# Another timetable for the six local layers of an eight-core transformer kernel, and a second buffer for the key and query sums

## The chip, the cores and the metric

The kernel runs on one Trainium2 chip, on all 8 cores (two dies of four). Each core computes one of the 8 sequences of the batch and exchanges nothing with the others. The time is the device time of the slowest core in microseconds (us). Engines: PE (TensorE), ACT (ScalarE), DVE (VectorE), POOL (GpSimd), and SP, which here only issues DMAs. Each engine works its own instruction list strictly in the written order and waits at semaphores.

## The reference

Input is `x` (8, 256, 128) and a context of the same shape. Four blocks of cross attention and feed-forward follow each other, each added through a tanh gate. The change touches only the feed-forward place of block 0, which is itself a small transformer of six layers:

```
for i in range(DEPTH):                       # 6 layers
    x = attn_layer(shift_tokens(x), Wqkv[i], q_scale[i], k_scale[i], Wo[i]) + x
    x = ffn_layer(shift_tokens(x), ln_g[i], ln_b[i], W1[i], b1[i], W2[i], b2[i]) + x
# attn_layer: qkv = x @ Wqkv; 16 heads of 64; q, k = l2norm(q) * qs, l2norm(k) * ksc;
#   rotary embedding of q and k; local attention: windows of 32 tokens, each looks at
#   itself and the window before it; softmax; @ Wo
# ffn_layer: layernorm, W1 to 2 x 341, a * gelu(gate), W2
```

Everything is float32; the 256 tokens of a core depend on earlier ones only through the look back of one window and the shift by one token.

## The kernel before

The 256 tokens of a core are two tiles of 128, the 16 heads are four groups of four heads. One **step** N is one group of one tile of one layer: `N = 8*d + 4*tile + n`, 48 steps in all. One **unit** u = 2*d + tile is a tile of a layer; after its four steps come its feed-forward operations. In this text the steps of a layer are called by their place: g0 to g3 are the four steps of tile 0, g4 to g7 those of tile 1.

Each step is the same row of small operations, written as functions per engine:

- PE `project` (L1229) makes queries and keys in PSUM. DVE `rope` (L1467, L1470 twice) multiplies them by cosine and sine tables into two SBUF tiles; ACT `square` (L1353) squares the raw ones; POOL `rotate` (L1438) adds the two tiles of rope.
- DVE `sum_squares` (L1476, L1478), ACT `norms` (L1367, L1369), and DVE `refine` (L1484, L1486, L1488) make the inverse norms. DVE `normalise_queries` (L1494) and POOL `normalise_keys` (L1445) apply them.
- PE `turn` (L1246) transposes, ACT `copy_turned` (L1374) copies out, PE `rows` (L1258, L1264) makes the scores, DVE `minima` (L1498), ACT `exps` (L1382, four of them), DVE `reciprocals` (L1504). DVE `scale_probs` (L1510) and POOL `normalise_probs` (L1450) scale one half of the probabilities each.
- PE `turn_probs` (L1277), ACT `copy_probs` (L1389), PE `sum_values` (L1294), ACT `copy_out` (L1394), PE `project_back` (L1308). Beside it run PE `values` (L1238) and ACT `copy_values` (L1360); for tile 1 SP gathers 128 value rows by DMA.
- Per unit: DVE `add_attention` (L1518), PE `center`, ACT `ffn_square`, PE `mean_square`, ACT `inverse_root` (L1403, L1405), DVE `scale_shift` (L1528, L1531), PE `pairs` (L1332), ACT `gelus` (a table load L1408, three L1412, a table load back L1414), DVE `gates` (L1538, three), PE `down` (L1340), DVE `update` (L1548, two). `update` of a unit writes the token tile from which `project` of the same tile of the next layer reads, so it must come before that.

The order of each engine's list is not written by hand. `TIMETABLE` gives every operation eight due times (one per step of a layer) or two (one per unit), `LAYER_TIME` is added per layer, and `in_order` sorts each engine's operations by due time:

```
due = [(d * LAYER_TIME + time, name, d * len(TIMETABLE[name]) + i)
       for name in names for d in range(DEPTH) for i, time in enumerate(TIMETABLE[name])]
```

The due times are no times of the chip; only the order that comes of them counts. Nearly all tiles between engines have two buffers (index `N % 2`); the array `sums` of `sum_squares` had one.

## Time and profile before

| | us |
|---|---|
| median of 3 runs (530.18 to 532.07) | 531.41 |
| the profiled execution's own time | 534.11 |
| its span on core 3, the slowest | 532.3 |
| spans of the other cores | 518.4 to 525.3 |
| local layers on core 3, from the first `rope` to the last `update` | 65.2 to 375.9 |
| DVE busy over the span | 344.1 (65%) |
| ACT busy over the span | 338.7 (64%) |
| PE busy over the span | 432.1 (81%) |

A PE row is busy while its matmuls are in the pipeline, so that share is high even where PE waits for others. The local layers take 311 of the 532 us. The six layers repeat the same pattern; the five intervals between the `update`s of tile 0 are alike. In the rows below that give busy time by stretch, the columns are: the stretch and its length, then busy us (and number of instructions) of PE, PE's weight loads, DVE, ACT and POOL, then the granted clock of PE as a share of full, the share of the DMA engines, and GB/s. In timelines the first two numbers are start and length in us, and in brackets stands how long the engine was idle before and for whom.

### The profile page before, as it was taken

To read this page: it belongs to the slowest core of one execution; us is meant where nothing else is said; L and a number is where in the kernel's file an instruction comes from. 1 tells how busy PE (TensorE), PEld (TensorE's weight loads), DVE (VectorE), ACT (ScalarE), POOL (GpSimd) and SP (SyncE) were. 2 spreads that over 40 slices of the span, in tenths; PEclk is the share of its full clock that TensorE was granted. 3 is DMA by queue.
4 is the path that set the end of the run, shared out by engine and by line. 5 is a ranking of instruction groups with operands and counts; after the bars stand their busy time and mean duration, and the time that the engine had idled before them with its cause. 6 is when DMAs were issued, how large, how long until landed. Compare 5 with 4: busy or idle time off the path is not lost. (4 is left out here: it accounts for less than half of the span.)

```text
span 532.3 us, 12267 instructions; the slowest of 8 cores (518.4 to 532.3 us)
## 1 busy us (share of the span) xinstructions
PE 432.1 (81%) x4404; PEld 286.4 (54%) x4404; DVE 344.1 (65%) x900; ACT 338.7 (64%) x989; POOL 150.1 (28%) x176
## 2 busy tenths in 40 slices
PE   8796178998989898898989898877699669966960
PEld 4375035656565556566565656565347546743730
DVE  2653378788878887978888888841263545364632
ACT  1563158888887988888888878873324443564630
POOL 1000145643555364536535463520000000000000
PEclk9797669999999999999999999985699995889975
DMA  5994000000060043006001600100000000000000
GB/s 142 288 312 158 1 1 10 23 12 1 24 217 5 2 138 108 1 12 223 13 2 36 208 2 2 31 11 1 1 1 1 2 0 1 2 2 1 2 1 10
DMA packets 9227, 26.75 MB, mean 50 GB/s; under 512 B 1872, under 2 KB 5712, under 8 KB 8272
## 3 DMA queue, kind: packets, MB, share of 16 engines
q1 hardware_dynamic: 8592, 25.02, 15.0%
q10 hardware_dynamic: 576, 0.96, 0.7%
q8 instruction: 36, 0.59, 0.4%
q14 instruction: 23, 0.19, 0.1%
HBM read 22.69 MB, written 0.13 MB: 43 GB/s over the span
## 5 line engine op out<-in xcount | busy, mean ns | idle before, releaser
L1382 ACT ACTIVATE scratch<-banks,l_mn 128x128 f32<-128x128 f32 x192 | 67.7, 371 | 0.3 <-DVE l_mn L1498 0.3
L1438 POOL TENSOR_TENSOR scratch<-scratch 128x512 f32<-128x512 f32 x48 | 60.9, 1270 | 17.3 <-DVE scratch L1470 17.3
L1229 PE MATMUL banks<-l_wa,l_y 128*128 128x512 f32 x96 | 51.9, 623 | 15.5 <-ACT scratch L1353 9.4
L1445 POOL TENSOR_TENSOR scratch<-scratch,l_rn 128x256 f32<-128x256 f32 x48 | 38.2, 796 | 91.1 <-DVE l_rn L1488 91.1
L1450 POOL TENSOR_TENSOR scratch<-scratch,l_rs 128x256 f32<-128x256 f32 x48 | 40.2, 837 | 42.0 <-DVE l_rs L1504 42.0
L756 DVE TENSOR_REDUCE x_mrow<-banks 128x2 f32<-128x512 f32 x64 | 40.6, 685 | 12.1 <-PE banks L630 11.7
L740 ACT ACTIVATE scratch<-banks 128x512 f32<-128x512 f32 x48 | 24.8, 602 | 29.1 <-PE banks L648 15.3
L1476 DVE TENSOR_REDUCE l_sums<-scratch 128x8 f32<-128x512 f32 x48 | 32.8, 683 | 15.9 <-ACT scratch L1353 15.9
L1246 PE MATMUL banks<-cf,scratch 128*128 128x128 f32 x192 | 31.7, 288 | 13.3 <-POOL scratch L1445 7.7
L1382 ACT ACTIVATION_READ_ACCUMULATOR scratch<-banks,l_mn 128x1 f32 x192 | 40.6, 212 | 0.0
L1467 DVE TENSOR_TENSOR scratch<-banks,l_tab 128x512 f32<-128x512 f32 x48 | 33.0, 687 | 11.2 <-POOL l_tab L1431 9.2
L748 POOL TENSOR_SCALAR x<-x,gbo 128x256 f32<-128x256 f32 x2 | 1.9, 932 | 124.8 <-DVE gbo L791 124.8
L351 ACT ACT_TABLE_LOAD x9 | 11.5, 1283 | 39.5 <-PEq L598 26.0
L1470 DVE TENSOR_TENSOR scratch<-banks,l_tab 128x256 f32<-128x256 f32 x96 | 35.7, 413 | 0.0
L1294 PEld LDWEIGHTS banks<-scratch 128*64 128x64 f32 x384 | 20.1, 139 | 27.4 <-ACT scratch L1389 25.9
L1510 DVE TENSOR_TENSOR scratch<-scratch,l_rs 128x256 f32<-128x256 f32 x48 | 33.4, 697 | 1.6
L1374 ACT ACTIVATE l_qkt<-banks 128x512 f32<-128x512 f32 x48 | 28.7, 598 | 8.9 <-PE banks L1246 6.6
L1498 DVE TENSOR_REDUCE l_mn<-banks 128x4 f32<-128x512 f32 x48 | 32.7, 680 | 2.1 <-PE banks L1264 1.9
L1353 ACT ACTIVATE scratch<-banks 128x512 f32<-128x512 f32 x48 | 28.3, 589 | 9.0 <-DVE scratch L1470 9.0
L1246 PEld LDWEIGHTS banks<-cf,scratch 128*128 128x128 f32 x192 | 20.5, 142 | 24.0 <-POOL scratch L1445 17.0
L148 PE MATMUL banks<-warm 128*128 128x512 bf16 x96 | 30.6, 452 | 3.1 <-ACT x_keys_r L478 2.0
L1238 PE MATMUL banks<-l_wa,l_y 128*128 128x256 f32 x96 | 31.2, 407 | 2.2 <-ACT l_o L1394 1.2
(207 smaller groups left out, 978.6 us busy)
## 6 DMA issues: line engine op xcount, KB each, us to landing
l_wa<-in_wa SPq DMA_DIRECT2D x6, 1536.0 KB, 9.4
l_wf<-in_wf SPq DMA_DIRECT2D x6, 580.5 KB, 8.3
l_wa<-in_wa SPq DMA_DIRECT2D x6, 512.0 KB, 10.5
w<-in_w SPq DMA_DIRECT2D x1, 2752.0 KB, 13.4
l_vm<-scratch SPq DMA_DIRECT2D x24, 96.0 KB, 2.1
l_qkscale<-in_qkscale SPq DMA_DIRECT2D x1, 768.0 KB, 17.2
l_vm<-scratch SPq DMA_DIRECT2D x24, 32.0 KB, 1.9
cf<-in_cf ACTq DMA_DIRECT2D x1, 448.0 KB, 9.4
```

What stands on the lines that cost most here:

```text
L756: dve.tensor_reduce(maxima.row[:, n, at:at + P + 16 + 1:P + 16], halves(bank_of("R", r)), AX.X, ALU.max, negate=True).then_inc(read.sem, 1)
L1229: pe.matmul(qk_bank, t.y[:, tile * P:(tile + 1) * P], weights(d)[:, n * BANK:(n + 1) * BANK], start=True, stop=True).then_inc(projected, 1)
L1246: mm = pe.transpose(t_bank[:, c * P:(c + 1) * P], t.qk[:, N % 2, c * P:(c + 1) * P], g.f("ident"))
L1382: ins = act.activation(t.pr[:, N % 2, x, :], r_bank[hh][:, c * P:(c + 1) * P], ACT.Exp, scale=-1.0, bias=t.mn[:, N % 2, x:x + 1], accum_ou ...
L1438: pool.tensor_tensor(qk, ta, tb, ALU.add).then_inc(rotated, 1)
L1445: pool.tensor_tensor(k, k, t.rn[:, N % 2, 4:].unsqueeze(2).broadcast_to([P, 4, LHD]), ALU.mult).then_inc(k_normed, 1)
L1450: pool.tensor_tensor(p, p, t.rs[:, N % 2, 0:2].unsqueeze(2).broadcast_to([P, 2, P]), ALU.mult).then_inc(p_normed, 1)
L1467: dve.tensor_tensor(ta, src, cos, ALU.mult)
L1470: ins = dve.tensor_tensor(tb[:, :, :, ROTATE[1 - half]], src[:, :, :, ROTATE[half]], sin[:, :, :, ROTATE[half]], ALU.mult)
L1476: dve.tensor_reduce(t.sums[:, :, 0], t.sq[:, N % 2, :].rearrange("p (h k) -> p h k", k=LHD), AX.X, ALU.add).then_inc(sq_reduced, 1)
L1498: dve.tensor_reduce(t.mn[:, N % 2, :].rearrange("p (h c) -> p h c", h=2), g.ps[:, 2:4, 0:SEQ].rearrange("p h (c k) -> p h c k", c=2), AX.X ...
L1510: dve.tensor_tensor(p, p, t.rs[:, N % 2, 2:4].unsqueeze(2).broadcast_to([P, 2, P]), ALU.mult).then_inc(p_scaled, 1)
```

## The change

The table of due times is replaced, and with it the order of all engines' lists within and between neighbouring steps. `sums` becomes two buffers, and `sum_squares` gets a wait for the second sum of the step two before. No operation is added or removed. The order of the POOL table building and of the DMA issues moves too.

```diff
-LAYER_TIME = 310
+LAYER_TIME = 940
 TIMETABLE = {
...
-    "normalise_queries": (478, 498, 553, 594, 647, 661, 704, 737),
+    "normalise_queries": (225, 344, 426, 525, 647, 701, 868, 957),
...
-        self.sums, self.n2 = sb("l_sums", [P, 8, 2], F32), sb("l_n2", [P, 2, 8], F32)
+        self.sums, self.n2 = sb("l_sums", [P, 2, 8, 2], F32), sb("l_n2", [P, 2, 8], F32)
...
                 dve.wait_ge(squared, N + 1)
-                dve.tensor_reduce(t.sums[:, :, 0], t.sq[:, N % 2, :].rearrange("p (h k) -> p h k", k=LHD), AX.X, ALU.add).then_inc(sq_reduced, 1)
+                after(dve, n2_ready, N - 1)
+                dve.tensor_reduce(t.sums[:, N % 2, :, 0], t.sq[:, N % 2, :].rearrange("p (h k) -> p h k", k=LHD), AX.X, ALU.add).then_inc(sq_reduced, 1)
                 dve.wait_ge(sq_reduced, N + 1)
-                dve.tensor_reduce(t.n2[:, N % 2, :], t.sums[:, :, :], AX.X, ALU.max).then_inc(n2_ready, 1)
+                dve.tensor_reduce(t.n2[:, N % 2, :], t.sums[:, N % 2, :, :], AX.X, ALU.max).then_inc(n2_ready, 1)
```

The diff shifts all later lines by one: L1476 of before is L1477 in the changed kernel, and so on.

**First place: DVE, one step in the middle of tile 1, between two ropes.** In the kernel before, from a rope to the next:

```order
L1467 TENSOR_TENSOR scratch<-banks,l_tab 128x512
L1470 TENSOR_TENSOR scratch<-banks,l_tab 128x8x32 x2
L1504 RECIPROCAL l_rs<-l_ps 128x4
L1510 TENSOR_TENSOR scratch<-scratch,l_rs 128x256
L1476 TENSOR_REDUCE l_sums<-scratch 128x8
L1478 TENSOR_REDUCE l_n<-l_sums 128x8
L1498 TENSOR_REDUCE l_mn<-banks 128x4
L1484 SCALAR_TENSOR_TENSOR l_nw<-l_rn 128x8
L1486 TENSOR_TENSOR l_nw<-l_nw,l_n 128x8
L1488 SCALAR_TENSOR_TENSOR l_rn<-l_nw,l_rn 128x8
L1494 TENSOR_TENSOR scratch<-scratch,l_rn 128x256
L1467 TENSOR_TENSOR scratch<-banks,l_tab 128x512
```

In the changed kernel, after the rope of g5:

```order
L1467 TENSOR_TENSOR scratch<-banks,l_tab 128x512
L1470 TENSOR_TENSOR scratch<-banks,l_tab 128x8x32 x2
L1505 RECIPROCAL l_rs<-l_ps 128x4
L1485 SCALAR_TENSOR_TENSOR l_nw<-l_rn 128x8
L1487 TENSOR_TENSOR l_nw<-l_nw,l_n 128x8
L1489 SCALAR_TENSOR_TENSOR l_rn<-l_nw,l_rn 128x8
L1499 TENSOR_REDUCE l_mn<-banks 128x4
L1495 TENSOR_TENSOR scratch<-scratch,l_rn 128x256
L1511 TENSOR_TENSOR scratch<-scratch,l_rs 128x256
L1477 TENSOR_REDUCE l_sums<-scratch 128x8
L1479 TENSOR_REDUCE l_n<-l_sums 128x8
L1467 TENSOR_TENSOR scratch<-banks,l_tab 128x512
```

Before, the three small operations of `refine` stood behind the sum of the same step; now they belong to the step before that sum, and stand ahead of it. `normalise_queries` and `scale_probs` now stand next to each other.

**Second place: POOL, the same stretch of tile 1.** Before, a step's share of the probabilities (L1450) came ahead of the next rotate (L1438):

```order
L1438 TENSOR_TENSOR scratch<-scratch 128x512
L1445 TENSOR_TENSOR scratch<-scratch,l_rn 128x256
L1450 TENSOR_TENSOR scratch<-scratch,l_rs 128x256
L1438 TENSOR_TENSOR scratch<-scratch 128x512
L1445 TENSOR_TENSOR scratch<-scratch,l_rn 128x256
```

It still does in most of tile 1, but two steps behind its rotate instead of one, and at the turn to the next layer two of them stand together:

```order
L1438 TENSOR_TENSOR scratch<-scratch 128x512
L1450 TENSOR_TENSOR scratch<-scratch,l_rs 128x256
L1445 TENSOR_TENSOR scratch<-scratch,l_rn 128x256
L1450 TENSOR_TENSOR scratch<-scratch,l_rs 128x256 x2
L1431 TENSOR_TENSOR l_tab<-cf,l_qkscale 128x2x64 x4
L1438 TENSOR_TENSOR scratch<-scratch 128x512
```

What moved is that the reciprocals that release L1450 are of older steps, so that L1450 is free to start right behind L1445.

**Third place: ACT, feed-forward of tile 0, which runs beside steps of tile 1.** Before:

```order
L1398 ACTIVATE f_sq<-banks 128x128
L1389 ACTIVATE scratch<-banks 128x512
L1374 ACTIVATE l_qkt<-banks 128x512
L1403 ACTIVATE f_rs<-banks,cf 128x128
L1405 ACTIVATE f_rs<-f_rs 128x128
L1353 ACTIVATE scratch<-banks 128x512
L1394 ACTIVATE l_o<-banks 128x256
L1408 ACT_TABLE_LOAD
L1412 ACTIVATE f_gl<-banks,l_wf 128x128 x3
L1414 ACT_TABLE_LOAD
```

In the changed kernel:

```order
L1398 ACTIVATE f_sq<-banks 128x128
L1374 ACTIVATE l_qkt<-banks 128x512
L1403 ACTIVATE f_rs<-banks,cf 128x128
L1405 ACTIVATE f_rs<-f_rs 128x128
L1394 ACTIVATE l_o<-banks 128x256
L1389 ACTIVATE scratch<-banks 128x512
L1374 ACTIVATE l_qkt<-banks 128x512
L1382 ACTIVATE scratch,l_ps<-banks,l_mn 128x128 x4
L1408 ACT_TABLE_LOAD
L1412 ACTIVATE f_gl<-banks,l_wf 128x128 x3
L1414 ACT_TABLE_LOAD
```

Between the inverse root and the table load of the gelu there now stand two copies of attention operands, another copy of turned queries and keys, and the exponentials of g6.

## Rows read from the trace of the kernel before

**Rows 1.** Busy time by engine in one layer and in the tail, core 3.

```profile
108.24:156.84 48.60, 43.35 (x446) 29.28 (x445) 40.99 (x115) 41.18 (x137) 24.34 (x28) 1.00 0.21 68
...
354.00:381.00 27.00, 18.90 (x109) 14.01 (x110) 5.33 (x15) 10.04 (x24) 1.60 (x2) 0.51 0.01 2
```

**Rows 2.** DVE timeline of one step of tile 1: start, length, instruction, idle before.

```profile
163.56 0.68 DVE L1467 TENSOR_TENSOR scratch<-banks,l_tab 128x512 f32<-128x512 f32 x1
...
165.02 0.42 DVE L1510 TENSOR_TENSOR scratch<-scratch,l_rs 128x256 f32<-128x256 f32 x1
...
165.98 0.69 DVE L1476 TENSOR_REDUCE l_sums<-scratch 128x8 f32<-128x512 f32 x1 [0.54 <-ACT scratch L1353]
...
166.79 0.68 DVE L1498 TENSOR_REDUCE l_mn<-banks 128x4 f32<-128x512 f32 x1
...
167.48 0.17 DVE L1484 SCALAR_TENSOR_TENSOR l_nw<-l_rn 128x8 f32<-128x8 f32 x1
...
168.08 0.42 DVE L1494 TENSOR_TENSOR scratch<-scratch,l_rn 128x256 f32<-128x256 f32 x1
...
168.43 0.68 DVE L1467 TENSOR_TENSOR scratch<-banks,l_tab 128x512 f32<-128x512 f32 x1
```

**Rows 3.** DVE timeline: first rope, a layer between tile-0 updates, last tile-0 update.

```profile
65.16 0.69 DVE L1467 TENSOR_TENSOR scratch<-banks,l_tab 128x512 f32<-128x512 f32 x1 [9.22 <-POOL l_tab L1431]
...
108.24 0.72 DVE L1548 SCALAR_TENSOR_TENSOR l_y<-banks,l_wf,l_mid 64x128 f32<-64x128 f32 x2 [0.43 <-PE banks L1340]
...
110.19 0.69 DVE L1467 TENSOR_TENSOR scratch<-banks,l_tab 128x512 f32<-128x512 f32 x1 [0.18 <-PE banks L1229]
...
134.94 0.69 DVE L1467 TENSOR_TENSOR scratch<-banks,l_tab 128x512 f32<-128x512 f32 x1 [0.15 <-PE banks L1229]
...
156.84 0.72 DVE L1548 SCALAR_TENSOR_TENSOR l_y<-banks,l_wf,l_mid 64x128 f32<-64x128 f32 x2 [0.43 <-PE banks L1340]
...
350.91 0.72 DVE L1548 SCALAR_TENSOR_TENSOR l_y<-banks,l_wf,l_mid 64x128 f32<-64x128 f32 x2 [0.43 <-PE banks L1340]
```

**Rows 4.** Timeline of all engines around one rotate of tile 0.

```profile
169.85 1.27 POOL L1438 TENSOR_TENSOR scratch<-scratch 128x512 f32<-128x512 f32 x1 [0.87 <-DVE scratch L1470]
169.89 1.51 DVE L1510 TENSOR_TENSOR scratch<-scratch,l_rs 128x256 f32<-128x256 f32 x1
...
171.08 0.79 POOL L1450 TENSOR_TENSOR scratch<-scratch,l_rs 128x256 f32<-128x256 f32 x1
```

**Rows 5.** All executions of L1510: shortest, median, longest ns.

```profile
L1510 DVE TENSOR_TENSOR scratch<-scratch,l_rs x48: 424/425/1519, 76.6 to 359.5; 128x256 f32<-128x256 f32 x48
```

**Rows 6.** DVE and ACT timelines of one feed-forward.

```profile
99.97 0.59 DVE L1518 TENSOR_TENSOR l_mid<-banks,l_y 64x128 f32<-64x128 f32 x2
...
103.64 0.34 DVE L1528 SCALAR_TENSOR_TENSOR f_xn<-banks,l_wf,f_rs 128x128 f32<-128x128 f32 x1
...
104.57 1.28 ACT L1408 ACT_TABLE_LOAD   x1
...
106.34 0.87 DVE L1538 SCALAR_TENSOR_TENSOR f_h<-banks,l_wf,f_gl 128x128 f32<-128x128 f32 x3 [1.24 <-ACT f_gl L1412]
```

**Rows 7.** The page's costliest groups: busy us, mean ns of one, idle before.

```profile
L1382 ACT ACTIVATE scratch<-banks,l_mn 128x128 f32<-128x128 f32 x192 | 67.7, 371 | 0.3 <-DVE l_mn L1498 0.3
...
L1229 PE MATMUL banks<-l_wa,l_y 128*128 128x512 f32 x96 | 51.9, 623 | 15.5 <-ACT scratch L1353 9.4
...
L1246 PE MATMUL banks<-cf,scratch 128*128 128x128 f32 x192 | 31.7, 288 | 13.3 <-POOL scratch L1445 7.7
...
L1374 ACT ACTIVATE l_qkt<-banks 128x512 f32<-128x512 f32 x48 | 28.7, 598 | 8.9 <-PE banks L1246 6.6
```

**Rows 8.** DVE timeline of the last unit.

```profile
359.27 0.18 DVE L1504 RECIPROCAL l_rs<-l_ps 128x4 f32<-128x4 f32 x1 [2.37 <-ACT scratch L1382]
...
365.40 0.59 DVE L1518 TENSOR_TENSOR l_mid<-banks,l_y 64x128 f32<-64x128 f32 x2 [5.49 <-PE banks L1308]
...
375.14 0.72 DVE L1548 SCALAR_TENSOR_TENSOR l_y<-banks,l_wf,l_mid 64x128 f32<-64x128 f32 x2 [1.74 <-PE banks L1340]
```

More of the change, by code:

```diff
@@ L1034 @@
 ROTATE = (slice(0, LHD // 2), slice(LHD // 2, LHD))
-LAYER_TIME = 310
+LAYER_TIME = 940
 TIMETABLE = {
-    "reload_wo": (0, 967),
-    "gather": (366, 413, 714, 761, 538, 615, 770, 843),
-    "rope": (432, 479, 502, 556, 594, 648, 672, 703),
-    "project": (447, 463, 492, 524, 594, 633, 675, 707),
-    "square": (449, 504, 541, 560, 621, 641, 685, 716),
-    "copy_values": (450, 513, 550, 582, 622, 642, 691, 742),
-    "values": (456, 472, 493, 576, 614, 645, 688, 722),
-    "sum_squares": (460, 483, 536, 571, 601, 652, 682, 717),
-    "norms": (463, 513, 546, 595, 626, 644, 691, 733),
-    "refine": (466, 495, 549, 592, 639, 659, 697, 734),
-    "turn": (470, 493, 539, 604, 641, 686, 722, 763),
-    "rows": (473, 516, 563, 630, 649, 691, 737, 769),
-    "normalise_queries": (478, 498, 553, 594, 647, 661, 704, 737),
-    "minima": (491, 543, 573, 609, 654, 689, 730, 776),
-    "copy_turned": (503, 541, 559, 618, 634, 683, 719, 757),
-    "reciprocals": (513, 558, 600, 651, 673, 707, 751, 791),
-    "scale_probs": (519, 558, 601, 652, 675, 710, 753, 791),
-    "turn_probs": (526, 589, 630, 662, 692, 751, 771, 789),
-    "rotate": (529, 550, 551, 591, 624, 644, 752, 780),
-    "normalise_keys": (533, 551, 582, 604, 632, 691, 759, 800),
-    "exps": (538, 554, 601, 627, 668, 703, 747, 782),
-    "sum_values": (557, 596, 641, 680, 712, 759, 780, 803),
-    "copy_probs": (559, 600, 627, 665, 697, 739, 774, 844),
-    "copy_out": (561, 608, 633, 671, 705, 748, 793, 851),
-    "project_back": (569, 614, 679, 699, 726, 789, 822, 832),
-    "normalise_probs": (581, 596, 605, 632, 712, 759, 806, 844),
-    "add_attention": (697, 860),
-    "ffn_square": (703, 866),
-    "inverse_root": (708, 870),
-    "center": (712, 838),
-    "mean_square": (713, 854),
-    "make_tables": (714, 549),
-    "scale_shift": (714, 876),
-    "gelus": (723, 876),
-    "gates": (725, 883),
-    "pairs": (729, 878),
-    "update": (731, 890),
-    "down": (745, 891),
-    "reload_ffn": (945, 1088),
-    "reload_qkv": (1089, 951),
@@ new lines @@
+    "gather": (-221, -141, -73, -14, 249, 329, 397, 456),
+    "make_tables": (0, 1),
+    "rotate": (79, 167, 233, 253, 411, 631, 699, 769),
+    "normalise_keys": (129, 224, 250, 298, 536, 681, 755, 787),
+    "rope": (129, 159, 261, 396, 470, 556, 659, 746),
+    "sum_squares": (155, 260, 303, 464, 526, 650, 769, 775),
+    "copy_values": (194, 261, 527, 582, 670, 735, 776, 837),
+    "square": (202, 252, 343, 440, 550, 647, 709, 770),
+    "refine": (214, 267, 368, 489, 619, 681, 863, 888),
@@ new lines @@
+    "project": (216, 359, 429, 557, 617, 683, 773, 852),
+    "norms": (219, 281, 407, 513, 623, 693, 778, 801),
+    "normalise_queries": (225, 344, 426, 525, 647, 701, 868, 957),
+    "normalise_probs": (252, 310, 549, 689, 745, 786, 885, 933),
+    "values": (252, 427, 658, 680, 762, 846, 875, 956),
+    "copy_turned": (303, 430, 488, 622, 679, 759, 903, 959),
+    "minima": (342, 439, 496, 641, 682, 834, 970, 1030),
+    "reciprocals": (423, 485, 576, 683, 761, 922, 979, 1056),
+    "exps": (425, 496, 606, 677, 746, 834, 1032, 1054),
@@ new lines @@
+    "reload_qkv": (-24, 446),
+    "scale_probs": (455, 546, 649, 712, 866, 944, 1031, 1066),
+    "turn": (473, 573, 609, 684, 778, 858, 988, 1073),
+    "rows": (538, 575, 660, 718, 818, 880, 1037, 1095),
+    "copy_probs": (561, 658, 729, 771, 893, 949, 1126, 1151),
+    "copy_out": (638, 708, 751, 817, 930, 1096, 1155, 1167),
+    "turn_probs": (644, 703, 813, 868, 968, 1062, 1152, 1201),
+    "sum_values": (691, 798, 854, 887, 1034, 1149, 1225, 1318),
+    "reload_wo": (280, 750),
+    "project_back": (763, 883, 896, 932, 1089, 1165, 1346, 1365),
@@ L1080 @@
+    "add_attention": (872, 1164),
+    "ffn_square": (901, 1220),
+    "inverse_root": (924, 1270),
+    "scale_shift": (951, 1222),
+    "reload_ffn": (493, 963),
+    "center": (970, 1390),
+    "gates": (992, 1364),
+    "mean_square": (1018, 1462),
+    "update": (1036, 1386),
+    "gelus": (1045, 1374),
+    "pairs": (1081, 1505),
+    "down": (1109, 1526),
 }
```

2 lines of the change are left out of this document (1 added, 1 removed).

## The prediction, made before the changed kernel was run

> **What bounds the kernel now.** I read busy time by stage first. In one layer of 48.6 us DVE is busy 41.0 and ACT 41.2, both short of full by 15%, and PE's clock is full [rows 1]. So neither engine's work sets the layer; the order does. The timeline of one step of tile 1 shows how: rope at 163.56, the next at 168.43, a cycle of 4.87 us [rows 2]. On DVE it is rope and reciprocals 1.46 (163.56 to 165.02), `scale_probs` 0.42 (some 0.34 until the next can start), an idle 0.54 until ACT has squared, the sums 0.81 (165.98 to 166.79), minima 0.69, `refine` 0.60, `normalise_queries` 0.35. Work is 4.25, the wait is the rest. The loop is rope, square, sums, norms, refine, rope, closed by the order of the list and not by data.
>
> There is a second loss. In two steps of tile 0 per layer `scale_probs` takes 1.51 instead of 0.42 us: 12 of its 48 executions, as a mean of 697 over a median of 425 also gives; POOL's rotate started 0.04 before it, and DVE ended 0.28 after the rotate did [rows 4, 5]. POOL's next operation was dispatched at 171.08, before the rotate ended, and yet ran only after the waiting DVE one (0.79 instead of 0.6 or so). So an operation of DVE with two SBUF inputs and one of POOL exclude each other, the one that started first has the right, and of two that wait the older is served. Rope, minima, sums and the gates, with one input in PSUM or one input in all, show no such long ones.
>
> The feed-forward of a unit is a chain of its own: `add_attention` 99.97, `scale_shift` 103.64, the table load 104.57, gates 106.34, update 108.24 [rows 3, 6], so 8.3 us, in which DVE also stands idle 1.24 for the gelu. Layers repeat every 48.6 (update of tile 0 at 108.24 and 156.84): 26.7 of them from that update to the first rope of tile 1 (134.94), 21.9 from there to the next update [rows 3].
>
> **What the new order does.** No work is added, so each half of the layer is summed along what ends last. Let 0 be the update of tile 0.
>
> *First half, update to first rope of tile 1.* Update to g0's rope 1.95, as now (108.24 to 110.19 [rows 3]). The list then has sums g0 and rope g1 directly behind: rope 1.34, square 0.6 (like the copy L1374, same size), project 1.1 (51.9 us over 48) [rows 7], with gaps 3.15, so rope g1 at about 5.2. Then refine g0, add_attention of the old tile 1, normalise g0, sums g1 fill DVE until rope g2 at 8.8. Its end is 10.1; ACT first copies and takes the inverse root, so its square is done at 11.1. Sums 0.8, minima 0.7: 12.8. The exponentials take 67.7/48 = 1.4, copy_turned 0.5 (0.6 long, overlapped), the table load 1.28 (104.57 to 105.85), from its end to the gates 0.5: 16.4. Gates to update 1.9 (106.34 to 108.24), update to rope 1.95: **20.3 us**, against 26.7 now. This half gets shorter because work of tile 0 is put off into the second.
>
> *Second half.* From g4's rope to add_attention of tile 0 DVE has four ropes, sums, refines, normalise_queries, minima, reciprocals and scale_probs: 4 x 4.25 = 17.0. Its wait for the square is gone, for reciprocals, refine, minima, normalise_queries and sums of older steps stand in between. But the shared access comes in. After `refine` of a step, POOL's L1445 starts 0.65 after refine's start and takes 0.6; L1450, whose reciprocals are long ready, follows at 1.22. DVE's minima end at 1.29, so `normalise_queries` comes 0.07 us late and waits: +0.4 each for g3 and g4. Behind g3, `scale_probs` meets the rotate: +0.3. Behind g4, `scale_probs` stands right after `normalise_queries`, and the rotate has been waiting since before: it takes 1.27, so +1.1. Once more +0.4 for g5 (L1450 ahead of `scale_probs`) and +0.4 for g6 (L1445 ahead of `normalise_queries`). Sum 3.0, so 20.0 to add_attention.
>
> From there: to `scale_shift` 3.0 (3.67 now, some 0.6 of it other DVE work). Scale_shift 0.6, normalise_queries g6 0.4, turn 0.7 (31.7/48 [rows 7]), copy_turned 0.5, exponentials g6 1.4, table load 1.28, to the gates 0.5, to update 1.9: 10.3. Now the table load follows the scale and shift directly and the same piece takes 8.3. Second half **30.3** against 21.9.
>
> The layer is 20.3 + 30.3 = 50.6, less 0.1 for roundings: 50.5 against 48.6. The five intervals cost 5 x 1.9 = **+9.5**.
>
> *The start.* First rope to first update is 43.1 (65.16 to 108.24 [rows 3]). In the new order there is no feed-forward in the first half; its four ropes need about 14.5, and 2 more with the reduced clock that PE has there (an estimate between 1 and 3), then 30.3: 46.8. **+3.7.**
>
> *The end.* Now the last update of tile 0 is at 350.91 and that of tile 1 at 375.14, 24.2 later, with PE's clock at 0.51 [rows 1, 3, 8]. In the new order g7's exponentials are already running at the update of tile 0, and its reciprocals come 1.35 later instead of 8.4 (359.27). From there the path is the same, 15.9 (359.27 to 375.14), and 0.3 for queued copies: 17.5. **-6.7.**
>
> The second buffer of the sums, its memset and the added wait cost nothing: the sum two steps before is always long done, and the wait stands behind a wait for a square that is later. It only allows sums g6 and g7 back to back. SP's gathers and reloads move, but a tile-1 step's value sums are at least five steps behind its values. These edits at nothing are covered by 4 us or more. PE and ACT keep slack: ACT's work is 41.2 of 50.5.
>
> Sum: 9.5 + 3.7 - 6.7 = +6.5 on the profiled 534.1, which is 2.7 above the median of the runs shown; from the median 531.4 this gives 537.9. I round to **537.5**.
>
> A rule of the Trainium skill belongs here (SBUF — State Buffer, section "SBUF: two separate sides"): the port pair of VectorE and GpSimd is an exclusive lock, taken by whichever starts first, by a DVE operation with two SBUF inputs and also by one in a two-port mode. The first part is what the 1.51 us row shows. By the second part L1531 (one SBUF tile in, one out) might wait for POOL's L1445 in the first half too; that would add some 0.3 us per layer, 539.5 in all. No row of before has the two in that order, and I leave it out.
>
> **Rivals.**
>
> *Port kept by DVE (faster).* If DVE's second operation in a row goes ahead of a POOL operation that has been waiting, the +1.1, +0.4 and +0.4 fall away: 1.9 less in each of six layers, -11.4, 526.5. For it: DVE's next instruction is dispatched before the last ends. Against: the row at 171.08, where the older waiter won. It decides below about 1.1 us of blocked time per layer, where the sum is zero.
>
> *No meeting at all (faster).* The 0.07 us by which POOL is ahead is small; if the steps drift, all 3.0 us fall away: -18, 520. Against: both distances are fixed chains of the same engine, alike in every step I looked at.
>
> *Clock (slower).* At the end of each half PE has 3 us with hardly any work (waiting for exponentials and gelu). The tail shows granted 0.51 and there add_attention to update takes 9.7 instead of 8.3 us [rows 1, 6, 8]. If the clock falls there in every layer, +1.4 x 6: 546.
>
> *The change does nothing.* The step is bound by work that any order has: the gain of the tail and the losses cancel, within 1.6 of 531.4. It lies between the forecast and the first rival.
>
> **How the numbers follow.** Forecast 0.47, clock 0.13, port kept 0.2, no meeting 0.1, cancelling 0.1. What can be told from no change is 0.3%, 1.6 us. Slower 0.59, within 0.11, faster 0.30. The range must leave out 2 in 10: from 522 (between the two faster rivals) to 544 (halfway up the clock rival). The forecast's own range is 533.5 to 542, from the blocked time (3.0 plus or minus 0.7 per layer).
>
> **What would show it.** Updates of tile 0 every 50.5 us (47.5 to 48.6 for the faster rivals); update to first rope of tile 1 20.3, from there to the update 30.3. L1495 of the changed kernel (L1494 now) with executions of 0.8 us, L1511 with some of 1.4 to 1.6 in tile 1; in the faster rivals all at 0.42. The wait for the square nearly gone, and in its place waits of the reciprocals for the exponentials (2 us per layer at g6) and of the gates for the gelu. Last unit 17 us after the last update of tile 0. The prediction is wrong if the second half is under 29 us, or if PE's clock is below full in the middle layers.

## The result, and the profile after

The changed kernel takes 537.64 us (median of 4, 536.21 to 539.17), the kernel before beside it 531.38 (530.18 to 532.07). The ratio is 1.0144, with a 95% interval of 1.0093 to 1.0196: slower by 1.4%. The forecast was 537.5, so the total is met within 0.2 us, but not for the reasons given. Two terms of the sum missed by 6 to 8 us each, in opposite directions (the order's own cost in the layers, and the clock, which was no term at all), and both signs that I had named as proof of an error appeared: the second half of a layer is under 29 us, and PE's clock is below full in the middle layers.

The profiled execution took 539.17 us, with a span of 537.4 on core 7 (the other cores 525.7 to 530.4). In all fences of timelines the columns are start, length, engine, line, operation and tiles, and in brackets the idle time before it and for whom. First DVE's timeline of the changed kernel (core 7): the first rope, the updates and the ropes behind them. It answers to [rows 3].

```profile
63.65 0.69 DVE L1467 TENSOR_TENSOR scratch<-banks,l_tab 128x512 f32<-128x512 f32 x1 [8.96 <-POOL l_tab L1431]
...
109.09 0.72 DVE L1549 SCALAR_TENSOR_TENSOR l_y<-banks,l_wf,l_mid 64x128 f32<-64x128 f32 x2
...
127.89 0.72 DVE L1549 SCALAR_TENSOR_TENSOR l_y<-banks,l_wf,l_mid 64x128 f32<-64x128 f32 x2
...
130.78 0.69 DVE L1467 TENSOR_TENSOR scratch<-banks,l_tab 128x512 f32<-128x512 f32 x1 [0.91 <-PE banks L1229]
...
159.25 0.71 DVE L1549 SCALAR_TENSOR_TENSOR l_y<-banks,l_wf,l_mid 64x128 f32<-64x128 f32 x2 [0.31 <-PE banks L1340]
...
162.64 0.69 DVE L1467 TENSOR_TENSOR scratch<-banks,l_tab 128x512 f32<-128x512 f32 x1 [1.62 <-PE banks L1229]
...
363.33 0.71 DVE L1549 SCALAR_TENSOR_TENSOR l_y<-banks,l_wf,l_mid 64x128 f32<-64x128 f32 x2
```

The update of tile 0 is at 109.09, the next at 159.25: one layer, 50.16. The first rope of tile 1 at 130.78 splits it into 21.7 and 28.5. The five intervals are 50.2, 51.7, 51.2, 51.3 and 49.9, in sum 254.24 (109.09 to 363.33). All five have a second half of 28.2 to 28.6; the first half is 21.7 or 23.0 to 23.2.

Read against [rows 3] the 5.1 us between the two spans divide as follows. The stage starts 1.5 earlier (63.65 for 65.16). From the first rope to the first update it takes 45.4 for 43.1, **+2.3**. The five layers take 254.2 for 242.7, **+11.6**. From the last update of tile 0 to that of tile 1 it takes 15.25 for 24.2, **-9.0**. What follows the stage takes 158.8 for 157.2, +1.6, without a change in its code.

The table of busy time by stretch answers to [rows 1], with the columns described there. The first row is a layer, the other two are short stretches around an update of tile 1 and one of tile 0:

```profile
109.09:159.25 50.16, 43.55 (x446) 30.92 (x448) 39.58 (x114) 41.62 (x139) 22.92 (x28) 0.96 0.21 66
127.90:131.30 3.40, 3.26 (x10) 1.72 (x9) 2.41 (x6) 2.79 (x12) 0.00 (x0) 0.50 0.49 126
158.60:162.00 3.40, 3.40 (x26) 2.54 (x25) 1.64 (x6) 2.69 (x11) 1.36 (x3) 0.51 0.00 0
```

DVE and ACT do the same work as in [rows 1] (39.6 and 41.6 us) in a longer layer. The granted clock is 0.96 and not 1.00, since it falls to 0.50, the lower of its two levels (1.2 instead of 2.4 GHz), in stretches of 3.4 us around seven of the ten updates between 90 and 358 us: all five of tile 1 and two of the five of tile 0. In sum that is 23.9 us on core 7; before it was 3.5, all of it behind the last update of tile 0.

The eight cores of this execution differ in it. Before, the five layers took 242.7 to 242.8 us on every core. Now they take 250.6 us on the two cores with 13.7 us at half clock, 254.2 on core 7 and 258.7 on the core with 34.1 us at half clock. So the layers' time follows the time at half clock, and core 7 is a middle case.

What PE did ahead of such a stretch is in its timeline of the changed kernel:

```profile
158.06 1.15 PE L1340 MATMUL banks<-f_h,l_wf 128*128 128x128 f32 x6 [1.64 <-DVE f_h L1539]
...
161.11 1.49 PE L1229 MATMUL banks<-l_wa,l_y 128*128 128x512 f32 x2
```

PE stands idle for 1.64 us before `down`, since the gates wait for the gelu and the gelu for its table. From the middle of `down` on PE runs slowly: `project` of the next layer, which the rope waits for, took 1.10 us in the same place before and takes 1.49 here. That is the 1.62 in front of the rope at 162.64. From update to rope it takes 3.4 us there (162.64 less 159.25) where it took 1.95 in [rows 3], and 2.9 for tile 1 (127.89 to 130.78), which took 1.9 before. Ahead of tile 1's `down` the hole is 1.81. Not every hole is followed by a fall: behind three of the five of tile 0, of the same 1.61 to 1.64 us, the clock stayed full. The page of the changed kernel shows the same in the group of `project`, which in [rows 7] had 51.9 us and a mean of 623 ns:

```profile
L1229 PE MATMUL banks<-l_wa,l_y 128*128 128x512 f32 x96 | 58.9, 699 | 14.8 <-ACT scratch L1353 12.1
```

The feed-forward of tile 0 answers to [rows 6]; DVE's and ACT's timelines of the changed kernel:

```profile
148.55 0.58 DVE L1519 TENSOR_TENSOR l_mid<-banks,l_y 64x128 f32<-64x128 f32 x2
...
151.46 0.35 DVE L1529 SCALAR_TENSOR_TENSOR f_xn<-banks,l_wf,f_rs 128x128 f32<-128x128 f32 x1 [0.73 <-ACT f_rs L1405]
...
155.35 0.18 DVE L1505 RECIPROCAL l_rs<-l_ps 128x4 f32<-128x4 f32 x1 [2.28 <-ACT scratch L1382]
...
157.14 0.87 DVE L1539 SCALAR_TENSOR_TENSOR f_h<-banks,l_wf,f_gl 128x128 f32<-128x128 f32 x3 [1.61 <-ACT f_gl L1412]
```
```profile
153.80 0.38 ACT L1382 ACTIVATE scratch<-banks,l_mn 128x128 f32<-128x128 f32 x1
...
155.34 1.28 ACT L1408 ACT_TABLE_LOAD   x1
```

From add_attention to update it takes 10.7 us (148.55 to 159.25), and 8.3 before [rows 3, 6]: four exponentials of step g6 (153.80 to 155.32) now stand between the scale and shift and the table load.

Where a POOL operation and a DVE operation meet, in the timeline of all engines (this answers to [rows 4]):

```profile
134.18 1.26 POOL L1438 TENSOR_TENSOR scratch<-scratch 128x512 f32<-128x512 f32 x1
134.46 1.26 DVE L1511 TENSOR_TENSOR scratch<-scratch,l_rs 128x256 f32<-128x256 f32 x1
...
138.04 0.46 DVE L1495 TENSOR_TENSOR scratch<-scratch,l_rn 128x256 f32<-128x256 f32 x1
138.18 0.80 POOL L1450 TENSOR_TENSOR scratch<-scratch,l_rs 128x256 f32<-128x256 f32 x1
138.42 0.83 DVE L1511 TENSOR_TENSOR scratch<-scratch,l_rs 128x256 f32<-128x256 f32 x1
138.93 1.45 POOL L1438 TENSOR_TENSOR scratch<-scratch 128x512 f32<-128x512 f32 x1
```

And all executions of the two DVE lines (shortest, median, longest ns), which answer to [rows 5]:

```profile
L1511 DVE TENSOR_TENSOR scratch<-scratch,l_rs x48: 414/426/1266, 79.2 to 364.9; 128x256 f32<-128x256 f32 x48
...
L1495 DVE TENSOR_TENSOR scratch<-scratch,l_rn x48: 392/422/837, 69.7 to 356.4; 128x256 f32<-128x256 f32 x48
```

Normalise_queries starts 0.14 ahead of L1450 (138.04 and 138.18) and goes first, in 0.46 (median 0.42). I had it 0.07 behind. Then each waits for the one before: L1450, `scale_probs` (0.83), rotate (1.45).

DVE's waits moved as the prediction said. The group of the sums on the page of the changed kernel, with the idle time before it last; and the waits of DVE in the layer from 109.09 to 159.25 (in total, times, longest):

```profile
L1477 DVE TENSOR_REDUCE l_sums<-scratch 128x8 f32<-128x512 f32 x48 | 32.4, 674 | 4.2 <-ACT scratch L1353 4.2
```
```profile
DVE f_h L1539 <- ACT f_gl L1412: 3.3, 2, 1.7
DVE l_rs L1505 <- ACT scratch L1382: 2.9, 2, 2.3
```

The wait for the square fell to 4.2 us (15.9 before), and the waits for the exponentials and the gelu grew in its place. In tile 1 the ropes start at 130.78, 135.65, 139.97 and 143.46, so 4.87, 4.32 and 3.49 apart where a step took 4.87 in [rows 2]: the first of these cycles holds the block of 0.84, and the last has no sums in it.

The last unit (DVE's timeline of the changed kernel) answers to [rows 8]:

```profile
364.67 0.18 DVE L1505 RECIPROCAL l_rs<-l_ps 128x4 f32<-128x4 f32 x1 [0.63 <-ACT scratch L1382]
370.16 0.59 DVE L1519 TENSOR_TENSOR l_mid<-banks,l_y 64x128 f32<-64x128 f32 x2 [4.85 <-PE banks L1308]
...
378.58 0.72 DVE L1549 SCALAR_TENSOR_TENSOR l_y<-banks,l_wf,l_mid 64x128 f32<-64x128 f32 x2 [1.03 <-PE banks L1340]
```

The reciprocals of g7 come 1.34 after the last update of tile 0, as forecast (1.35); from there it takes 13.9 and not 15.9. The clock is 0.79 in this stretch (363.3 to 379.3), where before it was 0.57 (350.9 to 375.9, core 3). The last unit, too, depends on the core: from the last update of tile 0 to that of tile 1 it takes 13.3 to 15.7 on the eight cores here, and took 20.0 (at a clock of 0.90) to 24.2 before. The 9.0 above compares two slowest cores; the medians of the eight differ by 5.9.

### The profile page after: what moved, and what is told of

It reads as the page before. It is cut to its first block and busy times, and to the rows that moved or that the text cites. A ratio compares the mean times of both kernels' runs of the same rounds, so it can differ in the third digit from the quotient of the medians.

```text
span 537.4 us, 12311 instructions; the slowest of 8 cores (525.7 to 537.4 us)
## 1 busy us (share of the span) xinstructions
PE 433.4 (81%) x4404; PEld 295.5 (55%) x4404; DVE 336.9 (63%) x900; ACT 340.6 (63%) x989; POOL 140.9 (26%) x176
## 3 DMA queue, kind: packets, MB, share of 16 engines
q1 hardware_dynamic: 8592, 25.02, 14.8%
## 5 line engine op out<-in xcount | busy, mean ns | idle before, releaser
L1229 PE MATMUL banks<-l_wa,l_y 128*128 128x512 f32 x96 | 58.9, 699 | 14.8 <-ACT scratch L1353 12.1
L1438 POOL TENSOR_TENSOR scratch<-scratch 128x512 f32<-128x512 f32 x48 | 65.5, 1365 | 3.3 <-DVE scratch L1470 3.2
L1445 POOL TENSOR_TENSOR scratch<-scratch,l_rn 128x256 f32<-128x256 f32 x48 | 30.3, 631 | 103.4 <-DVE l_rn L1489 103.4
L1450 POOL TENSOR_TENSOR scratch<-scratch,l_rs 128x256 f32<-128x256 f32 x48 | 35.0, 729 | 59.7 <-DVE l_rs L1505 59.3
L756 DVE TENSOR_REDUCE x_mrow<-banks 128x2 f32<-128x512 f32 x64 | 40.6, 685 | 13.8 <-PE banks L630 13.3
L740 ACT ACTIVATE scratch<-banks 128x512 f32<-128x512 f32 x48 | 24.8, 605 | 31.5 <-PE banks L648 17.8
L1382 ACT ACTIVATION_READ_ACCUMULATOR scratch<-banks,l_mn 128x1 f32 x192 | 42.3, 220 | 0.0
L1353 ACT ACTIVATE scratch<-banks 128x512 f32<-128x512 f32 x48 | 28.6, 596 | 20.1 <-DVE scratch L1470 19.1
L1277 PE MATMUL banks<-cf,scratch 128*128 128x128 f32 x192 | 32.9, 297 | 4.0 <-issue 3.6
L1477 DVE TENSOR_REDUCE l_sums<-scratch 128x8 f32<-128x512 f32 x48 | 32.4, 674 | 4.2 <-ACT scratch L1353 4.2
L1389 ACT ACTIVATE scratch<-banks 128x512 f32<-128x512 f32 x48 | 28.7, 599 | 9.5 <-PE banks L1277 9.5
L1277 PEld LDWEIGHTS banks<-cf,scratch 128*128 128x128 f32 x192 | 24.2, 153 | 14.7 <-issue 12.8
L1246 PE MATMUL banks<-cf,scratch 128*128 128x128 f32 x192 | 31.4, 288 | 0.8 <-issue 0.8
L1294 PE MATMUL banks<-scratch 128*64 128x64 f32 (+1 forms) x384 | 30.3, 264 | 1.7 <-ACT scratch L1360 1.2
## 6 DMA issues: line engine op xcount, KB each, us to landing
w<-in_w SPq DMA_DIRECT2D x1, 2752.0 KB, 13.7
```

Source lines behind the costliest of these rows:

```text
L756: dve.tensor_reduce(maxima.row[:, n, at:at + P + 16 + 1:P + 16], halves(bank_of("R", r)), AX.X, ALU.max, negate=True).then_inc(read.sem, 1)
L1229: pe.matmul(qk_bank, t.y[:, tile * P:(tile + 1) * P], weights(d)[:, n * BANK:(n + 1) * BANK], start=True, stop=True).then_inc(projected, 1)
L1246: mm = pe.transpose(t_bank[:, c * P:(c + 1) * P], t.qk[:, N % 2, c * P:(c + 1) * P], g.f("ident"))
L1277: mm = pe.transpose(p_bank[:, x * P:(x + 1) * P], t.pr[:, N % 2, x, :], g.f("ident"))
L1382: ins = act.activation(t.pr[:, N % 2, x, :], r_bank[hh][:, c * P:(c + 1) * P], ACT.Exp, scale=-1.0, bias=t.mn[:, N % 2, x:x + 1], accum_ou ...
L1438: pool.tensor_tensor(qk, ta, tb, ALU.add).then_inc(rotated, 1)
```

## The experiments

My theory after the result: the order alone costs about 3 us, the fallen clock about 8 to 10, the buffers nothing, and of the time that DVE and POOL spend blocked by each other only a part is on the path. Below, "the layers" are the five intervals between the updates of tile 0 (242.7 before, 254.2 after). Ratios are to the kernel before, run beside it.

**1. Only the two buffers and the wait, in the old order.** `TIMETABLE` and `LAYER_TIME` go back to the old numbers.

```diff
-LAYER_TIME = 940
+LAYER_TIME = 310
```

> The kernel before with the old timetable, and only the two buffers of the sums and the added wait. Theory: the buffer and the wait cost and bring nothing by themselves, the whole difference is the order: 531.4 us, within 0.3% of the kernel before, updates of tile 0 every 48.6 us. Rival: the single buffer held something back, or the added wait costs on DVE: off by 2 us or more.

Measured 530.38, ratio 0.9989 [0.9955, 1.0023]; the layers 242.6. DVE's timeline shows two updates of tile 0, 48.58 apart:

```profile
107.49 0.72 DVE L1549 SCALAR_TENSOR_TENSOR l_y<-banks,l_wf,l_mid 64x128 f32<-64x128 f32 x2 [0.43 <-PE banks L1340]
...
156.07 0.72 DVE L1549 SCALAR_TENSOR_TENSOR l_y<-banks,l_wf,l_mid 64x128 f32<-64x128 f32 x2 [0.43 <-PE banks L1340]
```

As the theory had it: the slower time is the order's alone.

**2. The new order with PE kept in work ahead of `down`.**

```diff
+                for _ in range(8):
+                    pe.matmul(g.ps[:, 6, P:BANK], g.warm[:, 0:P], g.warm[:, 0:BANK - P], start=True, stop=True, skip_group_check=True)
                 pe.wait_ge(gated, FFC * (u + 1))
```

> The changed kernel with eight extra matmuls of 384 columns on a zero tile in PE's list ahead of the wait of each `down`, into an unused part of a PSUM bank; nothing reads them. In the changed kernel the clock falls to half around the two updates of a layer (127.9 and 158.6 us on core 7, for 3.4 us each), and update to the next rope takes 2.9 and 3.4 us instead of 1.95. Theory: PE is idle for 1.6 us while ACT loads the table and works the gelu, the clock falls for it, and this costs about 2 us a layer: no record at half clock from 85 to 360 us, update to rope back at 1.95, updates of tile 0 every 48.8 instead of 50.8 us, some 10 to 12 us less in all: 526. Rival: the late rope comes of the matmuls that stand ahead of `project` in PE's list and not of the clock: then under 3 us are gained, 535 or more, and update to rope stays near 3.

Measured 528.39, ratio 0.9948 [0.9901, 0.9996]. PE's timeline, then DVE's around one update of tile 0, then the busy time from 90 to 358 us:

```profile
108.40 1.47 PE L1338 MATMUL banks<-warm 128*128 128x384 bf16 x8
110.07 0.94 PE L1342 MATMUL banks<-f_h,l_wf 128*128 128x128 f32 x6 [0.20 <-DVE f_h L1541]
```
```profile
159.97 0.72 DVE L1551 SCALAR_TENSOR_TENSOR l_y<-banks,l_wf,l_mid 64x128 f32<-64x128 f32 x2
...
162.03 0.69 DVE L1469 TENSOR_TENSOR scratch<-banks,l_tab 128x512 f32<-128x512 f32 x1
```
```profile
90.00:358.00 268.00, 246.15 (x2555) 172.66 (x2553) 215.24 (x618) 226.12 (x752) 122.63 (x148) 1.00 0.17 54
```

The matmuls fill the hole (0.20 idle for 1.64), the clock stays full (below: "the clock held"), and from update to rope it takes 2.1 and 2.0 us instead of 2.1 to 3.4 and 2.7 to 2.9. The rival, matmuls ahead of `project` as the cause of the late rope, would have kept it near 3. The layers take 245.9, 8.3 less than with the fallen clock; 7.5 of it lie in the first halves (105.2 in sum for 112.6). They are 245.9 to 246.1 on all eight cores, so the spread of 8 us between cores is gone with the falls. And they are 3.2 above before: that is what the order itself costs there. The kernel gained 9.3 where the theory had 10 to 12. With `start=True` these matmuls disturb the sum of `project_back` in the same PSUM bank; those of the runs from 5 on have `start=False` and leave it alone.

**3. `scale_probs` of g1 and g2 earlier, out of the rotate's way.**

```diff
-    "scale_probs": (455, 546, 649, 712, 866, 944, 1031, 1066),
+    "scale_probs": (455, 486, 577, 712, 866, 944, 1031, 1066),
```

> The changed kernel with two due times changed: `scale_probs` of g1 and g2 stand directly behind their `reciprocals` on DVE, where POOL has nothing in flight, instead of later, where each waits for a POOL operation (1.26 and 0.83 us instead of 0.42). Theory: these 1.27 us a layer are on the path, for DVE works through the second half of a layer nearly without a pause: both rows at 0.42 us, second half (first rope of tile 1 to update of tile 0) 27.2 instead of 28.4, the whole 7 us less, 530.5. Rival: what DVE no longer waits at the port it waits for exponentials or PE instead: rows at 0.42, but less than 2 us gained in all.

Measured 537.11, ratio 1.0120 [1.0064, 1.0175]. All executions of its L1511:

```profile
L1511 DVE TENSOR_TENSOR scratch<-scratch,l_rs x48: 414/425/1017, 80.8 to 365.9; 128x256 f32<-128x256 f32 x48
```

The lengths of L1511 above the shortest sum to 3.5 us instead of 10.4. The second half fell by 0.5 (27.7 to 27.8 us), but the first halves are at 21.7 to 23.6, and the clock stood at half for 30.7 us. The theory had 7 us less and fell: seven us less blocked moved the kernel by nothing that can be told. That the clock ate the gain is not shown by this run alone, as the cores of the changed kernel differ in their time at half clock by more (13.7 to 34.1) than these two runs do. With the clock held the same edit is worth 2.4 us in the layers (245.9 in run 2, 243.5 in run 5).

**4. One exponential instead of four in g6**, to shorten ACT's work ahead of the table load.

```diff
-                for x in range(4):
+                for x in range(1 if N % 8 == 6 else 4):
```

> The changed kernel with one of the four exponentials of `exps` in step g6 of each layer, instead of four; the other three are left out, and their probabilities and sums are those of an older step. In ACT's list this `exps` stands between the scale and shift of tile 0 and the table load of its gelu. Theory: it is on the chain from add_attention to update (10.7 us, 8.3 in the kernel before): 3 x 0.35 = 1.05 us less in that chain and in every layer, 6 us in all, 531.5. Rival: the chain is held by the transposes and the copy ahead of it, or DVE is the bound there: under 2 us gained.

Measured 528.56, ratio 0.9977 [0.9933, 1.0021]. Add_attention and update of tile 0 in DVE's timeline:

```profile
147.13 0.58 DVE L1519 TENSOR_TENSOR l_mid<-banks,l_y 64x128 f32<-64x128 f32 x2
...
156.57 0.72 DVE L1549 SCALAR_TENSOR_TENSOR l_y<-banks,l_wf,l_mid 64x128 f32<-64x128 f32 x2
```

That is 9.4, 1.1 less, as the theory had it. But the total fell by 9, more than six times 1.1. The layers take 245.9: the second halves lost 5.1 and the first halves, in which nothing was left out, 3.2. PE's hole ahead of tile 0's `down` is 0.6 here, and behind no update of tile 0 did the clock fall, on any core (update to rope 2.1). So a shorter hole changes the clock too, and the run mixes the two causes; run 12 was made to separate them.

**5. Run 2 and run 3 together.** The filling matmuls here have `start=False`.

> The changed kernel with the two former edits together: eight extra matmuls of 384 columns ahead of each `down`, here without the flag that starts an accumulation, since in the run before that flag disturbed the sum of project_back in the same PSUM bank; and `scale_probs` of g1 and g2 directly behind their reciprocals. With the matmuls alone the updates of tile 0 came every 48.9 us, with the early scale_probs alone the second half of a layer lost 0.6 us and the total nothing. Theory: the gain of the early scale_probs was eaten by the clock; with the clock held it shows: every 48.2 us, the whole 525, and so faster than both kernels. Rival: the late part of the layer is held by the exponentials and the gelu whatever DVE does: 48.9 us and 528.

Measured 523.34, ratio 0.9847 [0.9788, 0.9906], faster than both kernels and near the theory's 525 and 48.2. One layer in the table of busy time:

```profile
105.52:153.96 48.44, 44.85 (x463) 31.36 (x465) 38.66 (x115) 41.36 (x137) 22.68 (x28) 1.00 0.21 68
```

The layer is 48.4, as long as before (48.6), and the shorter end is kept. In runs 2 and 5 one layer of the five is 1.2 longer than the rest; the rows behind it come in the next section.

**6. The fill in the old order.**

> The kernel before with the same eight extra matmuls ahead of each `down` and nothing else. Theory: in the old order the clock does not fall in the middle layers, so nothing is to be had there: updates of tile 0 every 48.6 us; only the last unit may lose some of its time at half clock. 529 to 531 us, within 0.3 to 0.5% of the kernel before. Rival: the extra matmuls stand in the way of PE's own work (8 x 0.16 us ahead of each `down`): 50 us a layer and 540.

Measured 539.95, ratio 1.0181 [1.0129, 1.0232]. PE's timeline, and DVE's two updates of tile 0:

```profile
106.07 1.47 PE L1221 MATMUL banks<-warm 128*128 128x384 bf16 x8
107.38 0.83 PE L1345 MATMUL banks<-f_h,l_wf 128*128 128x128 f32 x6
```
```profile
108.25 0.72 DVE L1553 SCALAR_TENSOR_TENSOR l_y<-banks,l_wf,l_mid 64x128 f32<-64x128 f32 x2 [1.24 <-PE banks L1345]
...
158.51 0.71 DVE L1553 SCALAR_TENSOR_TENSOR l_y<-banks,l_wf,l_mid 64x128 f32<-64x128 f32 x2 [1.21 <-PE banks L1345]
```

The theory (no effect) fell, and the rival (matmuls in the way, 540) held. Here `down` follows the fill without a wait for the gates, and the update waits 1.24 for PE where it waited 0.43 [rows 3]. The layer is 50.3 for 48.6. PE's idle time ahead of tile 0's `down` was 0.33 to 0.36 us there and none ahead of tile 1's, less than the 1.47 that the matmuls take, and the clock, at full in these layers, had nothing to win. So the fill is no gain as such: it is one where PE has a hole and the clock falls.

**7. Run 5 with filling matmuls in the last unit's chain too.**

> As the kernel with both edits, and with extra matmuls also in the waits of the last unit (ahead of the last value sum, the last project_back, center, mean square, pairs, and more ahead of the last `down`). Theory: in the last 15 us of the local layers the clock is at half for want of work, and each matmul of the chain takes double: 2 us less from the last update of tile 0 to the last update, 523 in all. Rival: the chain there is table load, gelu and DVE, and the matmuls are small: under 0.7 us.

Measured 522.81, ratio 0.9845 [0.9793, 0.9897]; the last unit takes 14.8 us on every core, where run 5 had 13.3 to 16.2. Nothing is gained that can be told from run 5; the theory had 2 us.

**8. The fill in tile 0's units only.**

```diff
+                fill(8 if u % TILES == 0 else 0)
```

> The changed kernel with the extra matmuls ahead of `down` of tile 0 only, and the old place of scale_probs. Tells the two falls of the clock apart. Theory: the one around the update of tile 1 stays (update to first rope of tile 1 2.9 us instead of 2.0, in every layer), the one around the update of tile 0 is gone (update to rope 2.1 us in all layers): updates of tile 0 every 49.9 us, the whole 533. Rival: the two hang together, and both stay or both go.

Measured 534.48, ratio 1.0053 [1.0014, 1.0092], between the changed kernel and run 2, near the theory's 533. From update to rope it takes 2.1 in every layer behind the filled units, on all eight cores, and 2.0 to 2.9 behind the others, where the theory had 2.9 in every layer. The busy time from 90 to 358 us has a clock of 0.97:

```profile
90.00:358.00 268.00, 240.97 (x2449) 170.55 (x2448) 213.10 (x611) 221.17 (x736) 122.17 (x147) 0.97 0.17 54
```

The layers take 248.8 to 251.5 on the eight cores, against 245.9 to 246.1 with both holes filled and 250.6 to 258.7 with none. So the clock falls at tile 1's hole without tile 0's, and filling tile 0's alone wins a part. The other way round, tile 1's alone, no run shows.

**9 and 10. POOL's three operations of a step cut to a quarter**, once in run 5's kernel and once in the old order. It bounds what the blocked time can cost.

```diff
-                pool.tensor_tensor(qk, ta, tb, ALU.add).then_inc(rotated, 1)
+                pool.tensor_tensor(qk[:, 0:P], ta[:, 0:P], tb[:, 0:P], ALU.add).then_inc(rotated, 1)
```

> The kernel of the new order with the fill matmuls and the early scale_probs (523.3 us, tile-0 updates every 48.4 us), and POOL's three operations of a step cut to a quarter of their columns and less; the rest of rotate, normalise_keys and normalise_probs is left out. The time that DVE spends blocked at the port (12.5 us over the local layers by the lengths of L1484, L1494, L1510 and L1531 of before) should all but vanish. Theory: about half of what is left of it lies on the path, 1 us a layer: 47.4 us a layer, 517. Rival: the chain over exponentials and gelu holds the layer whatever DVE does: 48.2 or more. Shorter POOL operations also release transposes some 0.4 us sooner, which is in both numbers.

> The kernel before with the same three POOL operations cut; the rest of them is left out. Here DVE is blocked 15 us over the local layers, 2.2 us a layer in two executions of scale_probs of tile 0. Theory: they stand in DVE's list ahead of the sums, and the loop rope, square, sums, norms, refine, rope is closed over DVE, so about 0.6 of each 1.09 is on the path (the other 0.5 is the wait for the square that it covers): 1.2 us a layer, 47.4, and 524 in all; so the port costs the old order as much as the new. Rival: under 0.3 us a layer, 530.

Run 9 took 520.64, ratio 0.9832 [0.9789, 0.9876], run 10 516.91, 0.9772 [0.9729, 0.9816]. In run 9 `scale_probs` is free of blocks, but the second half is 27.6, the same as in run 5. DVE's timeline of run 9 shows what stands in their place:

```profile
L1516 DVE TENSOR_TENSOR scratch<-scratch,l_rs x48: 415/425/517, 80.7 to 353.8; 128x256 f32<-128x256 f32 x48
```
```profile
140.76 0.69 DVE L1504 TENSOR_REDUCE l_mn<-banks 128x4 f32<-128x512 f32 x1 [0.29 <-PE banks L1268]
...
147.51 0.59 DVE L1524 TENSOR_TENSOR l_mid<-banks,l_y 64x128 f32<-64x128 f32 x2 [0.25 <-PE banks L1312]
```

The minima wait for the scores and add_attention for `project_back`, both on PE. My theory (1 us per layer) fell: the layers take 242.8 for 243.5 in run 5. In the old order the same cut gave 1.9 us per layer, where the theory had 1.2; two updates of tile 0 in DVE's timeline of run 10, 46.66 apart:

```profile
107.63 0.71 DVE L1548 SCALAR_TENSOR_TENSOR l_y<-banks,l_wf,l_mid 64x128 f32<-64x128 f32 x2 [0.43 <-PE banks L1340]
...
154.29 0.71 DVE L1548 SCALAR_TENSOR_TENSOR l_y<-banks,l_wf,l_mid 64x128 f32<-64x128 f32 x2 [0.43 <-PE banks L1340]
```

The cut also makes the results of POOL come sooner, so 1.9 is an upper bound on the old order's blocking. The early `scale_probs` and the cut together gave the new order 0.6 per layer (245.9 in run 2, 242.8 in run 9), so the order more exposed to POOL was the old one.

**11. Run 7 with `scale_probs` of g3 earlier too (684 for 712).**

> The kernel with fill matmuls also in the last unit (522.8 us) and `scale_probs` of g3 too directly behind its reciprocals. In the second half g3's still takes 0.83 us behind POOL's L1450. Theory: its block moves to normalise_queries of g5, which then comes behind the same L1450, so nothing is gained: 48.4 us a layer, 522.8. Rival: 0.4 us a layer, 520.5.

Measured 524.22, ratio 0.9883 [0.9840, 0.9927]. The lengths of `scale_probs` (L1521 in this kernel and run 7's) above the shortest fell from 3.6 to 1.0 in sum, those of `normalise_queries` (L1505) rose from 4.2 to 6.8. The block moved on to the next operation with two SBUF inputs; nothing came of it, as expected.

**12. Run 4's edit in run 5's kernel, so with the clock held.**

> The kernel of the new order with fill matmuls and early scale_probs, and one exponential instead of four in step g6; the other three are left out. Without fill matmuls that cut took 1.1 us from add_attention to update in each layer, but 9 us in all, part of it the clock. Theory: with the clock held the price of these exponentials in the chain is seen alone: 47.3 instead of 48.4 us a layer, 517. Rival: most of the 9 us were the chain after all: 46.9 or less.

Measured 519.24, ratio 0.9796 [0.9751, 0.9842]. DVE's add_attention and update:

```profile
147.70 0.58 DVE L1524 TENSOR_TENSOR l_mid<-banks,l_y 64x128 f32<-64x128 f32 x2
...
157.62 0.72 DVE L1554 SCALAR_TENSOR_TENSOR l_y<-banks,l_wf,l_mid 64x128 f32<-64x128 f32 x2 [0.63 <-PE banks L1345]
```

The piece is 9.9 (10.4 in run 5), and the layers 240.9 (243.5): 0.5 per layer, half of what I expected. The update waits 0.63 for PE, and PE goes from the fill into `down` without a pause, so with less work on ACT the filling matmuls themselves stand in the way. So 0.5 is a lower bound on these exponentials' price in the chain, and run 4's 1.1 is the other bound. Six times 1.1 leaves some 2.5 of run 4's 9 us to the clock.

## Why the total was right and some of its steps were not

| step | forecast | after | clock held (run 2) |
|---|---|---|---|
| update of tile 0 to first rope of tile 1 | 20.3 | 21.7 to 23.2 | 20.8, once 22.0 |
| g4's rope to add_attention | 20.0 | 17.7 to 17.8 | 17.7 |
| add_attention to update | 10.3 | 10.5 to 11.0 | 10.5 |
| five layers, against before | +9.5 | +11.6 | +3.2 |
| first rope to first update | +3.7 | +2.3 | +2.9 |
| last unit | -6.7 | -9.0 | -8.1 |

*The clock* is the step that failed in kind. I had PE's clock at full in the layers and gave its fall 0.13, as a rival worth +1.4 x 6. It came, and run 2 prices it at 8.3 us in the layers of the slowest core. On the others the layers of the changed kernel are 4.7 to 12.8 above run 2's, in step with the time at half clock (13.7 to 34.1 us), so here some 0.35 us are lost for each us at half clock. The rival had its size nearly right and its place wrong: I had put it between add_attention and update, and most of it lies behind the update, up to the next rope. The forecast's first half of 20.3 missed for this reason (0.5 of it is left with the clock held), and in the fourth interval for one more, told below. The Trainium skill (TensorE: Matmul & The Clock Gate, section "HAM oscillation — how this bites in real kernels") tells of a kernel in which PE waits in every round of a loop, falls to the lower clock each time and pays for it again in the next round. The traces agree in kind, with waits for ACT in place of its waits for DMA: 23.9 us at half clock, and 0.0 once the holes are filled. They differ in that the clock fell in some rounds and not in each.

*The blocked time on the shared port* is the step that failed in size. From g4's rope to add_attention I had 17.0 of work and 3.0 blocked. DVE has no gap there, and of the measured 17.8 the long executions make 2.1: `scale_probs` of one step 0.84 (behind the rotate), of two steps 0.41 each, and `normalise_queries` of one step 0.42. So the work is 15.7, 1.3 less than I took: reciprocals overlap with their neighbours, and from one start to the next the minima take 0.60 and not 0.69. The blocked time is 0.9 less. One step of its derivation was wrong: the race that POOL was to win by 0.07 us DVE wins by 0.14, so that `normalise_queries` is mostly free and `scale_probs` behind it waits. That two waiters are served in the order in which they came, the ground on which I turned the faster rival down, held at 138.18 to 138.93. But even 2.1 overstates it: run 5 takes 0.5 per layer off by moving one pair, and with nearly all blocks gone nothing more comes, for PE's scores and `project_back` are late next (run 9; the 0.7 us that its layers gained lie in one interval, the one with the long L1532 below).

*Add_attention to update* was right: four exponentials ahead of the table load, 10.5 against 10.3 where the clock did not reach into it, and 8.3 before: 2.2 us more in every layer.

*The start* was +2.3 on this core; on the eight cores it took 44.5 to 47.1 us, against the forecast's 46.8 and 42.9 to 44.8 before. *The end* was right in its mechanism (reciprocals of g7 at 1.34) and too small by 2.3, as I had kept the old tail's 15.9, from a core at the slow end of the eight.

*The second buffer and its wait* cost nothing (run 1), as forecast.

*L1532 waits for POOL.* I had left out that L1532 (L1531 before), with one SBUF tile in and one out, might wait for POOL. It does. All its executions in the changed kernel, and the longest with what stood ahead of it on DVE and ran on POOL:

```profile
L1532 DVE TENSOR_SCALAR f_xn<-f_xn,l_wf x12: 286/334/1336, 101.9 to 373.3; 128x128 f32<-128x128 f32 x12
```
```profile
273.30 0.35 DVE L1529 SCALAR_TENSOR_TENSOR f_xn<-banks,l_wf,f_rs 128x128 f32<-128x128 f32 x1 [0.27 <-issue]
273.68 1.26 POOL L1438 TENSOR_TENSOR scratch<-scratch 128x512 f32<-128x512 f32 x1
273.69 1.34 DVE L1532 TENSOR_SCALAR f_xn<-f_xn,l_wf 128x128 f32<-128x128 f32 x1
```

In the other layers' units of tile 1 it is 0.46 long and waits some 0.2 us behind L1445; before it was never longer than 0.29. In the fourth interval DVE starts L1529 some 0.3 us late (0.27 idle, for nothing that the profile shows), and L1532 then comes 0.01 behind the rotate instead of ahead of it. Against the layer before, run 2's fourth interval is 0.34 longer by the late start and 0.88 by the longer L1532. The Trainium skill (SBUF — State Buffer, section "SBUF: two separate sides") has an operation in a 2-port mode excluded by POOL just as one with two SBUF inputs. The trace agrees with that for L1532, with 1.34 us for 0.29, though no run shows in which mode it works. I had quoted that clause and left it out of the sum.

So the sum holds through cancelling, and its 0.2 us is luck: the layers without the clock came out 6.3 under the forecast, the clock took 8.4, start and end together another 3.7 less, and what lies outside the stage gave 0.1 (1.5 less ahead of it, 1.6 more behind it; the cause of either stays open, and cores differ by as much). That is 6.5 - 6.3 + 8.4 - 3.7 + 0.1 = 5.0, the difference of the spans but for rounding. The forecast's own case (0.47) is not what happened: it was a cheaper order than forecast and the clock rival together.
